# A two-layer model on one core: VectorE opens each head's sum, indices made one head later, queries two heads at a time

## The chip, the cores and the metric

The kernel runs on one core of a Trainium2 chip. The metric is the time on the device in microseconds (us). Five engines work side by side: TensorE (PE; PEld is its weight load), VectorE (DVE), ScalarE (ACT), GpSimd (POOL) and SyncE (SP). Each runs its own instructions in order and waits for others by semaphores.

## The reference

The input is x, 2048 tokens of 128 numbers, and an adjacency matrix of 2048 x 2048. Layer one is graph attention over layer-normed x with 4 heads of 32; layer two is a causal attention with 8 heads of 128, whose keys and values come out of a product-key table. Cut to what matters here:

```python
x = x + gnn(layernorm(x), adj, ...)          # e = leaky(src_i + dst_j), masked softmax, times h, layernorm
xn = layernorm(x)
q = (xn @ Wq).reshape(n, 8, 128) * 128 ** -0.5
qp = (xn @ Wq_pk)                            # two halves of 64 per head
sim = einsum('pnhd,pkhd->pnhk', qp, pk_keys) # 2 x 128 similarities per head
scores, idx = top_k(sim, 16)                 # of each half
score = scores[0][..., :, None] + scores[1][..., None, :]     # 16 x 16 sums
final_scores, pk_idx = top_k(score, 16)      # 16 rows of the table
w = softmax(final_scores)
k = einsum('nhk,nhkd->nhd', w, keys_table[ind])
v = einsum('nhk,nhkd->nhd', w, values_table[ind])
x = x + causal_softmax(q @ k.T) @ v @ Wo
```

So each token and head gathers 16 rows of a table in memory, a row being a key and a value (256 numbers), and sums them with 16 weights.

## The kernel before

Tokens are worked in 16 tiles of 128, one per partition. A tile has 8 steps, one for each head h. Every engine has its own program of the same steps, with a software pipeline written out by hand: in step h of tile t

- GpSimd (L345 to L360) waits for the head's indices (`idx_ready`), and issues 16 gathers, one for each k, into the buffer `rows[:, k]`. Ahead of every fourth it waits for `row_free`, which VectorE gives when it has used those four rows of the head before. It runs up to one head ahead of VectorE.
- VectorE sums rows 2 to 15 (`combine`, L1151), even ones into `acc`, odd ones into `acc_odd`, and adds the two at the end (`combine_end`, L1167). Between the rows stand pieces of other work: the choice for head h+2 (`choose_first` to `choose_low`, L1176 to L1234: eight largest, their places, eight more, the sums of pairs, the sixteen largest), the indices of head h+2 (`index_match` to `index_end`, L1236 to L1260), the maximum of the scores of head h-2 (`row_max`, L1287), the output of head h-3 (`add_head`, L1298) and, in tiles 0 to 7, pieces of the graph layer: logits (`graph_piece`, L1106) and the adjacency mask (`mask_quarter`, L1097).
- ScalarE starts the two sums (`start_sums`, L510: rows 0 and 1, each times its weight), normalises the weights (`weights`, L476), copies positions and exponentials of the choice (`choice_copies`, L467), does the softmax exponentials, and copies between PSUM and SBUF.
- TensorE does the graph products (tiles 0 to 7), transposes the keys of head h-1 (`keys_transpose`, L854), attends for head h-2, computes scores of head h-1, the queries of all heads (at h = 0) and the similarities of two heads at a time (at odd h).

The order of the instructions is that of the code. Tiles with equal programs run in a loop: tiles 1 to 3, 9 to 11, and 13 and 14; all others have code of their own. Buffers that bind: 16 row buffers (a ring of four quarters), two pairs of accumulators, one set of `pos`, `posx`, `pidx` and `hot` for the indices.

## Time and profile before

| | |
|---|---|
| median of 3 runs | 2714.59 us (2706.23 to 2717.08) |
| profiled execution, its own time | 2712.23 us |
| its span, first to last instruction | 2709.7 us |
| busy: PE, PEld, DVE, ACT, POOL | 1950.8, 1441.5, 2162.3, 1370.2, 2004.7 us |
| share of the span: PE, DVE, ACT, POOL | 72%, 80%, 51%, 74% |
| chain that ended last | POOL 31%, issue 21%, PE 18%, DVE 14%, ACT 8%, DMA 7% |
| granted TensorE clock, mean | 0.770 |
| memory read | 289.25 MB, 107 GB/s over the span |

The table is the page's. "Busy" is the time in which an engine executes; register, branch, semaphore and DMA-issuing instructions don't count, but GpSimd's gathers do, as it writes their descriptors itself. The "chain that ended last" goes back from the last instruction to what released each one; "issue" is time in which an engine waited for nothing that the profile shows. A "group" is all instructions of one source line, one operation and one tile; after the bar stand its busy time, the mean of one, the idle time of the engine before it, and what ended that.

### The profile page before, as it was taken

How to read it: one execution, taken by the hardware profiler on the slowest of the kernel's cores; microseconds unless marked ns; L12 is line 12 of the kernel's file. 1: busy time of each engine (PE TensorE's matmuls, PEld its weight loads, DVE VectorE, ACT ScalarE, POOL GpSimd, SP SyncE). 2: the span in 40 equal slices, each digit the busy share in tenths (PEclk: the TensorE clock that was granted, in tenths of full speed). 3: DMA queues.
4: the chain of work that ended last, by engine and by line, in shares of the span. 5: the costliest groups of instructions: out<-in, count | busy, mean ns of one | idle time of the engine just before them, and what ended most of it. 6: DMA issues, size and time to landing. Idle time of an engine off the chain costs nothing.

```text
span 2709.7 us, 38932 instructions
## 1 busy us (share of the span) xinstructions
PE 1950.8 (72%) x9094; PEld 1441.5 (53%) x9094; DVE 2162.3 (80%) x8152; ACT 1370.2 (51%) x3060; POOL 2004.7 (74%) x2056
## 2 busy tenths in 40 slices
PE   7677778778788887887655666666666776767766
PEld 5455556555566665665533444444444554555555
DVE  5888888878888888888777777787777777777774
ACT  5566566656566666666643333333334433434333
POOL 2777777777777777777777777777777777777774
PEclk8667777767777878878677777777778788788788
DMA  3334433433433433333333333333333333333332
GB/s 91 107 120 120 120 118 104 119 118 119 119 105 118 120 119 119 119 103 104 104 105 106 105 105 105 104 105 103 104 105 106 103 103 106 104 104 103 104 104 65
DMA packets 105737, 292.39 MB, mean 108 GB/s; under 512 B 33488, under 2 KB 37200, under 8 KB 103376
## 3 DMA queue, kind: packets, MB, share of 16 engines
q0 software_dynamic: 98304, 268.57, 34.4%
q1 hardware_dynamic: 6960, 21.59, 2.4%
q8 instruction: 54, 0.88, 0.1%
q14 instruction: 131, 1.07, 0.1%
q10 hardware_dynamic: 288, 0.28, 0.0%
HBM read 289.25 MB, written 1.05 MB: 107 GB/s over the span
## 4 chain that ended last, share of the span: by engine, by line
POOL 31%; issue 21%; PE 18%; DVE 14%; ACT 8%; DMA 7%; POOLq 0%; ACTq 0%; DVEq 0%; PEldq 0%
POOL rows L358 31%; DMA rows<-kv,idx 7%; PE p_o L874 6%; PE p_s L863 5%; DVE acc_odd L1160 3%; DVE acc L1160 2%; PE p_c L837 2%; DVE besti L1203 1%; ACT pt L442 1%; PE p_x L799 1%; DVE rest L1193 1%; DVE best L1198 1%; ACT L465 1%; DVE max_half L1285 1%; DVE besti L1192 1%
## 5 line engine op out<-in xcount | busy, mean ns | idle before, releaser
L358 POOL DMA_INDIRECT rows<-kv,idx x2048 | 1984.4, 969 | 652.2 <-issue 608.6
L874 PE MATMUL p_o<-pt,v 128*128 128x128 f32 x2560 | 527.5, 378 | 286.1 <-ACT pt L442 285.9
L874 PEld LDWEIGHTS p_o<-pt,v 128*128 128x128 f32 x2560 | 475.2, 281 | 336.9 <-ACT pt L442 336.9
L1160 DVE SCALAR_TENSOR_TENSOR acc<-rows,wgt,acc 128x256 f32<-128x256 f32 x896 | 429.0, 479 | 208.8 <-DMA rows<-kv,idx 101.0
L1160 DVE SCALAR_TENSOR_TENSOR acc_odd<-rows,wgt,acc_odd 128x256 f32<-128x256 f32 x896 | 426.9, 476 | 107.2 <-DMA rows<-kv,idx 100.9
L863 PE MATMUL p_s<-k_t,q_t 128*128 128x512 f32 x640 | 398.9, 764 | 29.2 <-PE p_o L874 18.2
L799 PE MATMUL p_x<-cst,prob 128*128 128x128 f32 x1280 | 255.3, 353 | 161.6 <-ACT prob L487 152.0
L442 ACT ACTIVATE pt<-p_x 128x512 f32<-128x512 f32 x560 | 316.1, 594 | 102.3 <-PE p_x L799 95.4
L837 PEld LDWEIGHTS p_c<-k_t,pt 128*128 128x128 f32 x1920 | 297.4, 237 | 48.5 <-ACT pt L442 40.7
L837 PE MATMUL p_c<-k_t,pt 128*128 128x32 f32 x1920 | 295.6, 309 | 24.7 <-ACT pt L442 24.5
L799 PEld LDWEIGHTS p_x<-cst,prob 128*128 128x128 f32 x1280 | 201.6, 184 | 182.0 <-issue 102.3
L471 ACT ACTIVATE posx<-pos 128x864 uint16<-128x864 uint32 x128 | 117.8, 921 | 341.0 <-DVE pos L1234 340.5
L863 PEld LDWEIGHTS p_s<-k_t,q_t 128*128 128x128 f32 x640 | 143.7, 245 | 187.8 <-issue 185.6
L487 ACT ACTIVATE prob<-p_s,neg_max 128x1024 f32<-128x1024 f32 (+1 forms) x224 | 192.5, 865 | 52.8 <-DVE neg_max L1291 52.6
L1285 DVE TENSOR_REDUCE max_half<-p_s 128x1 f32<-128x1024 f32 (+1 forms) x128 | 137.4, 1088 | 95.7 <-PE p_s L863 66.8
L799 PE MATMUL p_x<-cst,v 128*128 128x128 f32 x960 | 163.4, 310 | 44.8 <-issue 18.4
L799 PEld LDWEIGHTS p_x<-cst,v 128*128 128x128 f32 x960 | 132.1, 171 | 81.9 <-issue 42.0
L1115 DVE CUSTOM_DVE_ANT_0 v<-k_t,p_s 128x512 f32<-128x512 f32 x240 | 159.0, 680 | 19.1 <-ACT k_t L448 18.9
L448 ACT ACTIVATE k_t<-p_s 128x512 f32<-128x512 f32 x240 | 131.8, 601 | 48.5 <-PE p_s L831 48.1
L830 PE MATMUL p_s<-k_t 128*128 128x512 bf16 x240 | 108.5, 452 | 64.6 <-DVE umax L1115 48.4
L496 ACT ACTIVATE o_t<-p_o 128x128 f32<-128x128 f32 x128 | 35.2, 275 | 216.7 <-PEq L877 216.7
L1254 DVE TENSOR_REDUCE idx<-hot 128x16 uint32<-128x864 uint16 x128 | 132.2, 1033 | 0.2 <-DVE wrec L1251 0.2
(180 smaller groups left out, 2699.6 us busy)
## 6 DMA issues: line engine op xcount, KB each, us to landing
rows<-kv,idx POOLq DMA_INDIRECT x2048, 2.8
v<-adj SPq DMA_DIRECT2D x16, 1024.0 KB
out<-x SPq DMA_DIRECT2D x16, 64.0 KB
x<-x SPq DMA_DIRECT2D x2, 384.0 KB, 4.9
rows<-wqpk SPq DMA_DIRECT2D x1, 512.0 KB, 10.3
rows<-keys SPq DMA_DIRECT2D x1, 512.0 KB, 12.5
wq_s<-wq SPq DMA_DIRECT2D x1, 512.0 KB, 12.3
wo_s<-wo SPq DMA_DIRECT2D x1, 512.0 KB, 13.4
```

Source lines behind the costliest of these rows:

```text
L358: nc.gpsimd.indirect_dma_start(out=rows[:, k, :], out_offset=None, in_=kv, in_offset=bass.IndirectOffsetOnAxis(ap=idx[:, h, k:k + 1], axis=0),
L442: nc.scalar.activation(pt[:, n % 2, :], p_x[:, n % 2, :], ACT.Copy).then_inc(x_free, 1)
L448: nc.scalar.activation(relu[:, c % 2, :], p_l[c % 2], ACT.Relu, scale=1.0 / ALPHA - 1.0).then_inc(relu_ready, 1)
L487: nc.scalar.activation(prob[:, start:end], p_s[:, start:end], ACT.Exp, bias=neg_max[:, b:b + 1], accum_out=psum_row[:, b, i:i + 1]).then_i ...
L799: last = nc.tensor.transpose(bank[:, i * P:(i + 1) * P], source[:, (4 * g + i) * P:(4 * g + i + 1) * P], ident)
L837: blocks(u[p % 2], NT, lambda m, block_t: nc.tensor.matmul(p_c[:, 0:GD], block_t, h_all[:, m, j * GD:(j + 1) * GD], start=(m == 0), stop=( ...
L863: last = nc.tensor.matmul(bank, q_t[:, h % MH, :], k_t[:, c, h % MH, :], start=True, stop=(c < chunks - 1))
L874: blocks(prob, 4 * chunks, lambda m, block_t: nc.tensor.matmul(p_o[:, 0:P], v[:, m, h % MH, :], block_t, start=(m == 0), stop=(m == 4 * ch ...
L1115: nc.vector.tensor_tensor_reduce(u[b][:, c * BANK:(c + 1) * BANK], relu[:, c % 2, :], p_l[c % 2], 1.0, LOWEST, ALU.add, ALU.max, umax[:, c ...
L1160: ins = nc.vector.scalar_tensor_tensor(to, rows[:, k, :], wgt[:, h, k:k + 1], to, ALU.mult, ALU.add)
L1254: paired[0] = mark(nc.vector.tensor_reduce(idx[:, w, :], hot[:], AX_X, ALU.add))
L1285: return mark(nc.vector.tensor_reduce(max_half[:, i:i + 1], p_s[:, start:end], AX_X, ALU.max))
```

## The change

- `start_sums`, `weights` and `combine_end` go. VectorE multiplies row 0 by its weight into the accumulator and adds rows 1 to 15 to it. There is one accumulator per head, four in rotation (`SUMS`), instead of an even and an odd one, two each. VectorE also normalises the weights, behind the indices.
- The indices of head h+1 are made in step h, behind rows 7, 8, 9 and 10, instead of those of head h+2 behind rows 12 to 15. The last parts of the choice for head h+2 move back: the second maxima behind row 10, their places behind row 13, the pairs behind row 14, the top and the low half behind row 15.
- The maximum of the scores stands behind row 0 (in two halves, behind rows 0 and 1, where there are more than two blocks of keys), the first two logit pieces behind rows 1 and 2, the output of head h-3 behind row 3. Mask quarters: one per step, behind row 6, instead of four in each of steps 3 and 7.
- TensorE makes the queries two heads at a time in steps 0 to 3. The similarities come in steps 0, 2, 5 and 6 instead of 1, 3, 5 and 7.
- ScalarE's copies of the choice stand at the end of its step, and the root of the layer norm behind the graph's exponential.

```diff
@@ combine, VectorE
-            def combine(t, h, rows_now):
-
-                for k in rows_now:
-                    to = acc_odd[:, h % 2, :] if k % 2 else acc[:, h % 2, :]
-                    dve.wait_ge(row_in[k], nth(t, h) * 16)
-                    if k == 2:
-                        dve.wait_ge(started, nth(t, h, 2, 1))
-                    elif k > 3:
-                        dve.wait_ge(*done[k % 2])
+            def combine(t, h, k):
+
+                to = acc[:, h % SUMS, :]
+                dve.wait_ge(row_in[k], nth(t, h) * 16)
+                if k == 0:
+                    if not (isinstance(t, int) and t == 0 and h < SUMS):
+                        dve.wait_ge(kv_ready, nth(t, h) - (SUMS - BUFFERS))
+                    if weighed[0]:
+                        dve.wait_ge(dve_step, weighed[0])
+                    ins = nc.vector.tensor_scalar(to, rows[:, k, :], wgt[:, h, k:k + 1], None, ALU.mult)
+                else:
+                    dve.wait_ge(*done[0])
                     ins = nc.vector.scalar_tensor_tensor(to, rows[:, k, :], wgt[:, h, k:k + 1], to, ALU.mult, ALU.add)
...
-            def combine_end(t, h):
-                even = acc[:, h % 2, :]
-                dve.wait_ge(*done[1])
-                nc.vector.tensor_tensor(even, even, acc_odd[:, h % 2, :], ALU.add).then_inc(acc_ready, 1)
@@ index_end, VectorE
+                weighed[0] = mark(nc.vector.tensor_scalar(wgt[:, w, :], wgt[:, w, :], wrec[:, h % 2:h % 2 + 1], None,
+                                                          ALU.mult))
@@ body, ScalarE
-            def start_sums(t, h):
...
                     if h + 1 < pieces or pieces == MH:
                         graph_relu(t, h + 1, (0, 1))
-                    if choose:
-                        weights(t, h + 2)
-                    if h == 0:
-                        for b in range(2):
-                            take_c(q_t[:, 4 * b:4 * b + 4, :].rearrange("p a b -> p (a b)"), p_c[:, :],
-                                   scale=float(D) ** -0.5)
+                    if norm_now:
+                        sqrt_step()
+                    if h < MH // 2:
+                        take_c(q_t[:, 2 * h:2 * h + 2, :].rearrange("p a b -> p (a b)"), p_c[:, 0:2 * P],
+                               scale=float(D) ** -0.5)
                     if h == 5 and nxt:
                         take_c(xn2_t[:], p_c[:, 0:P])
-                    if h % 2 and (h < 4 or nxt):
-                        take_sim(t, (h + 3) // 2)
-                    if h < MH - 1 or nxt:
-                        start_sums(t, h + 1)
+                    if h in (0, 2) or nxt and h in (5, 6):
+                        take_sim(t, {0: 2, 2: 3, 5: 4, 6: 5}[h])
+                    if choose:
+                        choice_copies(t, h + 2)
@@ body, VectorE
+                    combine(t, h, 7)
+                    if follow:
+                        index_match(t, h + 1)
+                    combine(t, h, 8)
+                    if follow:
+                        index_pick(t, h + 1)
+                    combine(t, h, 9)
+                    if follow:
+                        index_sum(t, h + 1)
+                    combine(t, h, 10)
+                    if follow:
+                        index_end(t, h + 1)
                     if choose:
                         choose_second(h + 2, 0)
                         choose_second(h + 2, 1)
```

On VectorE, in tile 8, the end of step 2 and the beginning of step 3 stood like this before (the first row adds row 14 of its head). `hot`, `wrec` and `idx` belong to the indices, `max_half` and `neg_max` to the maximum of the scores, `prec` and `x` to the output of an earlier head.

```order
L1160 SCALAR_TENSOR_TENSOR acc<-rows,wgt,acc 128x256 [waits dve_step,row_in14]
L1251 RECIPROCAL wrec<-wsum 128x1 [waits wsum_ready]
L1254 TENSOR_REDUCE idx<-hot 128x16 [waits dve_step]
L1160 SCALAR_TENSOR_TENSOR acc_odd<-rows,wgt,acc_odd 128x256 [waits dve_step,row_in15]
L1260 TENSOR_SCALAR idx<-idx 128x16 [waits dve_step]
L1170 TENSOR_TENSOR acc<-acc,acc_odd 128x256 [waits row_free]
L1285 TENSOR_REDUCE max_half<-p_s 128x1 [waits s_ready] x2
L1291 TENSOR_REDUCE neg_max<-max_half 128x1 [waits dve_step]
L1303 TENSOR_TENSOR prec<-psum_row 128x1 [waits aexp_ready]
L1304 RECIPROCAL prec<-prec 128x1 [waits dve_step]
L1308 SCALAR_TENSOR_TENSOR x<-p_o,prec,x 128x128 [waits y_ready,dve_step]
L1160 SCALAR_TENSOR_TENSOR acc<-rows,wgt,acc 128x256 [waits started,row_in2,y_free]
```

The same place of the changed kernel begins with row 0 of the next head:

```order
L1204 MAX top<-prest 128x8 [waits dve_step]
L1205 MAX_INDEX pos<-top,prest 128x8 [waits dve_step]
L1133 TENSOR_SCALAR acc<-rows,wgt 128x256 [waits dve_step,kv_ready,row_in0]
L1258 TENSOR_REDUCE max_half<-p_s 128x1 [waits s_ready]
L1136 SCALAR_TENSOR_TENSOR acc<-rows,wgt,acc 128x256 [waits dve_step,row_in1]
L1258 TENSOR_REDUCE max_half<-p_s 128x1 [waits s_ready]
L1264 TENSOR_REDUCE neg_max<-max_half 128x1 [waits dve_step]
L1136 SCALAR_TENSOR_TENSOR acc<-rows,wgt,acc 128x256 [waits dve_step,row_in2]
L1136 SCALAR_TENSOR_TENSOR acc<-rows,wgt,acc 128x256 [waits dve_step,row_in3]
```

The last row of a head was followed by the last index instruction and the addition of the two accumulators; now row 0 of the next head, a TENSOR_SCALAR, comes right behind the low half of the choice, and the two halves of the maximum have a row between them. Ahead of that, in step 2 of the changed kernel, the indices of head 3 stand between rows 7 and 11:

```order
L1136 SCALAR_TENSOR_TENSOR acc<-rows,wgt,acc 128x256 [waits dve_step,row_in7]
L1210 TENSOR_TENSOR hot<-posx,iota 128x864 [waits pos_ready]
L1136 SCALAR_TENSOR_TENSOR acc<-rows,wgt,acc 128x256 [waits row_free,row_in8]
L1215 TENSOR_TENSOR hot<-hot,pidx 128x864 [waits dve_step]
L1136 SCALAR_TENSOR_TENSOR acc<-rows,wgt,acc 128x256 [waits dve_step,row_in9]
L1222 RECIPROCAL wrec<-wsum 128x1 [waits wsum_ready]
L1225 TENSOR_REDUCE idx<-hot 128x16 [waits dve_step]
L1136 SCALAR_TENSOR_TENSOR acc<-rows,wgt,acc 128x256 [waits dve_step,row_in10]
L1231 TENSOR_SCALAR idx<-idx 128x16 [waits dve_step]
L1233 TENSOR_SCALAR wgt<-wgt,wrec 128x16
L1169 MAX best<-rest 128x8 [waits dve_step] x2
L1136 SCALAR_TENSOR_TENSOR acc<-rows,wgt,acc 128x256 [waits dve_step,row_in11]
```

GpSimd waits for the TENSOR_SCALAR that writes `idx` before it issues the next head's first gather. Before, that instruction stood behind row 15, for the head after next (above).

On ScalarE the second half of step 2 of tile 4 stood like this before. `posx`, `pidx` and `wgt` are the copies of the choice, `pt` and `o_t` those of the attention, `v,gsum` is the graph's exponential, `acc` and `acc_odd` are the two started sums:

```order
L471 ACTIVATE posx<-pos 128x864 [waits top_ready]
L472 ACTIVATE pidx<-pair 128x54
L473 ACTIVATE wgt,wsum<-top,neg_top 128x16
L496 ACTIVATE o_t<-p_o 128x128 [waits ot_ready]
L455 ACTIVATE v,gsum<-v,neg_umax 128x2048 [waits u_ready]
L448 ACTIVATE k_t<-p_s 128x512 [waits l_ready] x2
L480 ACTIVATE wgt<-wgt,wrec 128x16 [waits idx_ready]
L519 ACTIVATE acc<-rows,wgt 128x256 [waits row_in0,kv_ready,w_ready]
L519 ACTIVATE acc_odd<-rows,wgt 128x256 [waits row_in1]
```

The same half step of the changed kernel, with a copy of queries (`q_t`) and one of similarities (`sim`):

```order
L446 ACTIVATE pt<-p_x 128x512 [waits pt_used,x_ready] x2
L492 ACTIVATE o_t<-p_o 128x128 [waits ot_ready]
L459 ACTIVATE v,gsum<-v,neg_umax 128x2048 [waits u_ready]
L452 ACTIVATE k_t<-p_s 128x512 [waits l_ready] x2
L434 ACTIVATE q_t<-p_c 128x256 [waits c_ready]
L434 ACTIVATE sim<-p_c 128x512 [waits c_ready,sim_free]
L475 ACTIVATE posx<-pos 128x864 [waits c_free,top_ready]
L476 ACTIVATE pidx<-pair 128x54
L477 ACTIVATE wgt,wsum<-top,neg_top 128x16
```

The normalised weights and the two started sums are gone, and the copies `posx` and `pidx` have moved to the end of the step, where they wait for the choice (`top_ready`).

## Rows read from the trace of the kernel before

**Rows 1.** The page, sections 5 and 6: gathers: count, busy, mean ns, idle; us to landing.

```profile
L358 POOL DMA_INDIRECT rows<-kv,idx x2048 | 1984.4, 969 | 652.2 <-issue 608.6
...
rows<-kv,idx POOLq DMA_INDIRECT x2048, 2.8
```

**Rows 2.** Stretches: start:end, length, busy of PE, PEld, DVE, ACT, POOL (instructions), clock, DMA.

```profile
73.17:2681.04 2607.87, 1878.04 (x8645) 1384.25 (x8645) 2112.72 (x7972) 1319.09 (x2965) 1984.38 (x2048) 0.77 0.38 110
2681.04:2709.74 28.70, 19.35 (x110) 14.16 (x110) 7.27 (x18) 9.86 (x20) 0.00 (x0) 0.88 0.03 8
```

**Rows 3.** GpSimd in order of time, the first gather: start, length, what, [idle before].

```profile
73.17 1.10 POOL L358 DMA_INDIRECT rows<-kv,idx  x1 [28.67 <-issue]
```

**Rows 4.** Waits of VectorE: who waited for whom, total us, times, longest.

```profile
DVE acc L1160 <- DMA rows<-kv,idx: 101.0, 222, 1.7
...
DVE acc L1160 <- ACT acc_odd L519: 95.2, 64, 2.8
```

**Rows 5.** VectorE in order of time, tile 10, head 7 row 15 to head 0 row 11.

```profile
1707.86 0.47 DVE L1160 SCALAR_TENSOR_TENSOR acc_odd<-rows,wgt,acc_odd 128x256 f32<-128x256 f32 x1
...
1713.30 0.69 DVE L1285 TENSOR_REDUCE max_half<-p_s 128x1 f32<-128x512 f32 x1 [3.13 <-issue]
...
1715.79 0.35 DVE L1308 SCALAR_TENSOR_TENSOR x<-p_o,prec,x 128x128 f32 x1 [1.31 <-issue]
1716.36 0.48 DVE L1160 SCALAR_TENSOR_TENSOR acc<-rows,wgt,acc 128x256 f32<-128x256 f32 x1 [0.23 <-DVE x L1308]
...
1718.07 0.48 DVE L1160 SCALAR_TENSOR_TENSOR acc<-rows,wgt,acc 128x256 f32<-128x256 f32 x1
...
1723.78 0.47 DVE L1160 SCALAR_TENSOR_TENSOR acc<-rows,wgt,acc 128x256 f32<-128x256 f32 x1
1724.16 0.48 DVE L1160 SCALAR_TENSOR_TENSOR acc_odd<-rows,wgt,acc_odd 128x256 f32<-128x256 f32 x1
```

**Rows 6.** GpSimd, that head: gather 0, gather 10, and the next head first gather.

```profile
1706.17 0.95 POOL L358 DMA_INDIRECT rows<-kv,idx  x1 [0.30 <-issue]
...
1718.75 0.95 POOL L358 DMA_INDIRECT rows<-kv,idx  x1 [0.30 <-issue]
...
1726.72 0.95 POOL L358 DMA_INDIRECT rows<-kv,idx  x1 [0.30 <-issue]
```

**Rows 7.** Groups of instructions by line (columns as on the page, section 5).

```profile
L1160 DVE SCALAR_TENSOR_TENSOR acc<-rows,wgt,acc 128x256 f32<-128x256 f32 x896 | 429.0, 479 | 208.8 <-DMA rows<-kv,idx 101.0 <-ACT acc_odd L519 95.2 <-DVE x L1308 6.4
...
L1254 DVE TENSOR_REDUCE idx<-hot 128x16 uint32<-128x864 uint16 x128 | 132.2, 1033 | 0.2 <-DVE wrec L1251 0.2
...
L1239 DVE TENSOR_TENSOR hot<-posx,iota 128x864 uint16<-128x864 uint16 x128 | 77.0, 601 | 13.7 <-ACT pidx L472 13.6
...
L1192 DVE FIND_INDEX8 besti<-best,sim 128x8 uint32<-128x128 f32 x256 | 72.7, 284 | 0.0
...
L1170 DVE TENSOR_TENSOR acc<-acc,acc_odd 128x256 f32<-128x256 f32 x128 | 54.5, 425 | 0.1
...
L1101 DVE TENSOR_SCALAR v<-v 128x512 bf16<-128x512 f32 x56 | 24.9, 445 | 0.0
```

**Rows 8.** VectorE across the jump of a loop, into tile 2, head 0.

```profile
402.43 0.48 DVE L1160 SCALAR_TENSOR_TENSOR acc_odd<-rows,wgt,acc_odd 128x256 f32<-128x256 f32 x1
...
408.11 0.69 DVE L1295 TENSOR_REDUCE neg_max<-p_s 128x1 f32<-128x512 f32 x1 [4.74 <-issue]
```

**Rows 9.** GpSimd: the first gather of that tile and head 1.

```profile
420.61 0.94 POOL L358 DMA_INDIRECT rows<-kv,idx  x1 [0.30 <-issue]
```

**Rows 10.** A long gather, and what VectorE ran as it began.

```profile
481.39 1.31 POOL L358 DMA_INDIRECT rows<-kv,idx  x1 [0.30 <-issue]
...
480.77 0.57 DVE L1101 TENSOR_SCALAR v<-v 128x512 bf16<-128x512 f32 x1
```

**Rows 11.** The end of the last sum on VectorE, and TensorE behind it.

```profile
2683.82 0.42 DVE L1170 TENSOR_TENSOR acc<-acc,acc_odd 128x256 f32<-128x256 f32 x1
...
2684.30 0.43 PE L857 MATMUL p_c<-cst,acc 128*128 128x128 f32 x1 [5.17 <-DVE acc L1170]
```

184 lines of the change are left out of this document (74 added, 110 removed).

## The prediction

> **What bounds the kernel now.** I read the page first, for the costliest group, then the order of time of that group's engine, then the stretches, and last VectorE's waits. Section 5 has 2048 gathers on GpSimd, 16 rows for each of 128 heads (16 token tiles of 8 heads). They are busy 1984.4 us, 969 ns each, and the engine was idle 652.2 us before them [rows 1]. The first starts at 73.17 us, behind 28.67 us of waiting for the first head's indices [rows 3]. That leaves 652.2 - 28.7 = 623.5 us for 2047 gaps, 0.305 us each. Of all gaps of GpSimd in the order of time, one is larger than 0.31 us, the first. So the queue never waits for an index or for a free buffer: it issues from 73.17 us to 2681.04 us back to back, and the kernel's span is
>
> 73.2 (ahead) + 1984.4 + 623.5 (the queue) + 28.7 (behind it) = 2709.8 us [rows 1 to 3].
>
> VectorE, at 80% the next candidate, is busy 2112.7 of the queue's 2607.9 us [rows 2], and it waits both for landed rows (101.0 us before the even sum, as much before the odd one) and for the two rows that ScalarE starts (95.2 us) [rows 4]. Waiting of an engine that is behind the queue is slack. What it costs the kernel is nothing, as long as GpSimd's gap stays at 0.30 us.
>
> **The change part by part, made against the profiled execution** (span 2709.7 us, its own time 2712.2 us; the median of the three runs shown is 2714.6 us, 0.09% above it). The question in each part is whether it touches one of the four terms.
>
> *The indices a head behind their choice.* This is the one part that can stop the queue. Before, step h of VectorE made the indices of head h+2 behind its rows 12 to 15, a whole head ahead of need. Now step h makes those of head h+1 behind rows 7 to 10, and GpSimd may issue row 0 of head h+1 only then. The margin has to be worked out where VectorE is late. In tile 10, head 0, VectorE waits until 1713.30 us for the scores, adds a head at 1715.79 and does row 2 at 1716.36, row 4 at 1718.07, row 10 at 1723.78 [rows 5]; GpSimd issued this head's row 0 at 1706.17 and issues the next head's at 1726.72 [rows 6]. After the change rows 0 to 3 lie ahead of or beside these waits, so row 4 takes the place of row 2, at 1716.36. From row 4 to finished indices: 7 rows at the pitch of 0.39 us (row 10 to row 11: 0.38) = 2.73; the first maxima and the first placing = row 2 to row 4 less two rows, 1.71 - 0.78 = 0.93; the second placing 0.52; the match and the pick, 0.601 each with 0.08 us overlapped, 1.04; the sum of 1.033 us with its reciprocal 1.02; the last addition 0.12. Together 6.36 us, so 1722.7 us, against 1726.7 needed: 4.0 us to spare. Where VectorE isn't late, row 10's landing sets the time: issued at 1718.75, landed 2.8 us later at 1721.6 [rows 1, 6], then 0.39 and 0.12: again over 4 us to spare. That is the ordinary head.
>
> The tightest place is the jump of a loop over tiles. Before tile 2 VectorE ends its last row at 402.8 us and then stands 4.74 us for which no releaser shows [rows 8]. After: 402.8 + 1.15 (the top and the low choice, now behind row 15) + 4.74 = 408.7; row 0 0.4, the maximum 0.6, rows 1 to 3 1.2, two logit pieces 1.2, the add 1.0 = 413.1; then 6.36 and a mask quarter of 0.35 = 419.8 us, against 420.61 us [rows 9]: 0.8 us to spare. There are five such jumps (into tiles 2, 3, 10, 11, 14). I count no loss, and 2 us for each jump head and the one after, 20 us in all, as the other end.
>
> *The choice copies at the end of ScalarE's step, the queries two heads at a time, the similarities earlier.* ScalarE used to stand at the end of its step for the indices and for row 1 of the next head (the 95.2 us on VectorE's side [rows 4]); now it stands for the last of the choice, and then copies for 1.2 us. The match needs these copies only behind row 7, some 11 us into the head. All of it lies beside the queue: 0, and the price if the cover goes is in the 20 us above.
>
> *Rows 0 and 1 on VectorE, the closing addition gone, the weights on VectorE.* One multiply of 128x256, one more multiply-add (0.39 us), a multiply of 16 numbers, less the addition (0.425 us, pitch 0.34 [rows 7]). No row shows the multiply at that size; it lies between half the 445 ns of the mask's TENSOR_SCALAR of 128x512 and the 479 ns of the multiply-add [rows 7], and I take 0.27. So VectorE gets about 0.27 + 0.39 + 0.1 - 0.34 = 0.4 us per head, 54 us in all, 83% instead of 81% of the queue's time. It had 20% idle, so 0. One accumulator instead of two: each row now waits for the row before, but a piece of other work lies between nearly all; rows 11 to 13 in late tiles lose 0.2 us each, in slack.
>
> *What VectorE does to a gather's own length.* A gather takes 0.945 us in the plain case; the mean is 0.969, so 0.024 x 2048 = 49 us of the queue are lengthenings, 0.38 us per head. The one at 481.39 us took 1.31 us, with the mask's TENSOR_SCALAR and then the index match running as it began [rows 10]. The count of two-input instructions stays (15 multiply-adds for 14 and the addition). Spread over the 22 or so such instructions of a head, one costs 0.38 / 22 = 0.017 us: the new multiply adds 128 x 0.017 = 2 us. Ends: all the 49 us gone if the new order keeps VectorE clear of each gather's start; 0.12 us per new multiply, 15 us, if it meets the worst of rows 10 a third of the time. I take +2.
>
> The page SBUF — State Buffer of the Trainium skill, section Who interferes with whom, says that a TENSOR_SCALAR in a two-port mode shuts GpSimd out for the whole instruction, while an instruction with two SBUF inputs meets only GpSimd's reads. By that rule the new multiply is worse than the addition that it replaces, which is the third rival below; the rows show single hits of 0.36 us, not how often.
>
> *Ahead and behind.* The first indices are made as before: 0. Row 0 of head 1 is needed at about 94 us; its indices come by the sum above near 89.5. Behind the queue the last sum loses the addition: 2684.30 is TensorE's start, 0.48 us after the addition's at 2683.82 [rows 11]; with it gone the transposition starts 0.45 us sooner: -0.5 us. The rest of the 28.7 us is a chain of maximum, exponential and products which nothing here touches.
>
> Sum: 0 - 0.5 + 2 = +1.5 on the span, less a little that earlier pacing may give back, which I set at -2: 2714 us at the median.
>
> **The rivals.**
> Late indices, slower. Where VectorE reaches row 4 later than 6.4 us before the next head's row 0, GpSimd waits for the difference, and nothing makes it up. For it speak the 0.8 us at the jumps, and that the maximum now has two rows among it; against it 4 us elsewhere. Ten heads at 2 us give 2734 us; from a common shortfall of 0.2 us in all heads it would be slower by 1%.
> Cleaner gathers, faster. VectorE starts each head sooner and is then held by landings, at a fixed place of the gather's period. If this takes 20 of the 49 us: 2694 us. Against it: half the instructions are only moved.
> The multiply against the queue, slower: 15 us, 2729 us.
> The change does what it seems to: if VectorE's waits for ScalarE (95.2 us) held the kernel, it would come to 2714 - 95 = 2620 us. Against it the 0.30 us gaps, all alike.
>
> **How the numbers follow.** Forecast 0.66, late indices 0.12, cleaner gathers 0.12, the multiply 0.07, waits gone 0.03. A measurement of this kernel can tell about 0.5%, 14 us, from no change. Faster: 0.12 + 0.03 = 0.15; slower 0.12 + 0.07 = 0.19; within 0.5%: 0.66. The range goes from 2697, halfway into the cleaner gathers, to 2736, over both slower cases as priced.
>
> **What would show it.** GpSimd's idle time before the gathers stays near 652 us, with every gap 0.30 us; a gap of more than that at a head's first gather, released by VectorE's index addition, shows late indices, first in heads 0 and 1 of tiles 2, 3, 10, 11 and 14. The mean gather stays at 965 to 975 ns; 960 or less is the second rival, 977 or more the third. VectorE's wait for ScalarE's rows is gone, and its wait for landed rows is no smaller. ScalarE's busy time falls and moves nothing. A first gather later than 73.2 us, or a tail over 28.7 us, would say that I misread the ends.

## The result, and the profile after

The changed kernel takes 2728.8 us (median of 5 runs, 2725.9 to 2730.2), the kernel before 2713.7 us (median of 5 runs, three of them those of the table of the kernel before): a ratio of 1.0050, 95% interval 1.0036 to 1.0064. It is slower by half a per cent, where I forecast no change (2714 us). The profiled execution took 2729.35 us, its span is 2727.5 us.

Page of the changed kernel: busy time by engine, and the groups of the gathers and of VectorE's rows.

```profile
PE 1864.5 (68%) x8974; PEld 1411.4 (52%) x9094; DVE 2232.9 (82%) x8408; ACT 1252.5 (46%) x2708; POOL 2018.0 (74%) x2056
...
L362 POOL DMA_INDIRECT rows<-kv,idx x2048 | 1997.7, 975 | 656.8 <-issue 613.1
L1136 DVE SCALAR_TENSOR_TENSOR acc<-rows,wgt,acc 128x256 f32<-128x256 f32 x1920 | 922.1, 480 | 331.8 <-DMA rows<-kv,idx 304.3
```

The gathers are busy 13.3 us more than in [rows 1] (975 for 969 ns), and the idle time ahead of them is 4.6 us more. The same place in the program divides both kernels' queues: gather 960, after which no graph piece is left. GpSimd's gathers alone, in the stretch before it and the one behind it, first of the kernel before, then of the changed one:

```profile
73.17:1302.59 1229.42, 937.00 (x961) 0.76 0.39 115
1302.59:2681.99 1379.40, 1047.37 (x1088) 0.77 0.36 104
```

```profile
73.30:1323.68 1250.38, 953.64 (x960) 0.75 0.38 114
1323.68:2699.15 1375.47, 1044.05 (x1088) 0.77 0.36 105
```

The loss, 21.0 us, is all in the graph tiles; the late tiles gained 3 to 4 us. (x961 counts one gather twice, at the edge of the stretch.) 17 of the 21 us are the gathers' own length, the rest gaps.

Not all of this is the change's. The median gather, which nothing disturbs, differs between the two profiles too (count, shortest, median and longest in ns; first the kernel before):

```profile
L358 POOL DMA_INDIRECT rows<-kv,idx x2048: 942/946/1375, 73.2 to 2680.1; - x187
L362 POOL DMA_INDIRECT rows<-kv,idx x2048: 943/949/1570, 73.3 to 2698.2; - x187
```

It is 946 or 947 ns in nine of the sixteen profiled executions and 949 in the other seven, and the ordinary gap between gathers is 0.2 ns longer in these seven: the changed kernel's and the last six experiments (extra_sums_before, rqf_swap, light_first, breaks, extra_sums_breaks, best). The kernel before is among both groups, by extra_sums_before, and so is the changed order; so this goes with the execution and not with the program. The mean of the gathers that VectorE doesn't meet (the account follows) rises by 2.7 ns, 5 us or a little more over 2048 gathers. Of the 13.3 us that leaves some 8 us for VectorE. The queue's growth of 18.0 us becomes some 12, where the medians say 15; which kind of execution the five runs of the kernel before were is not shown. In the ratios of the experiments below this plays no part, because each was run beside the kernel before.

Who held GpSimd, and what VectorE waited for, in the changed kernel (total us, times, longest):

```profile
POOL rows L362 <- issue: 613.1, 1916, 28.7
POOL rows L362 <- DVE idx L1231: 27.6, 79, 1.6
...
POOL rows L362 <- DVE acc L1136: 16.2, 53, 0.3
```

```profile
DVE acc L1136 <- DMA rows<-kv,idx: 304.3, 634, 3.4
DVE std L1115 <- ACT std L469: 33.3, 13, 4.7
DVE acc L1133 <- issue: 15.6, 7, 3.1
```

VectorE's wait for ScalarE's rows, 95.2 us in [rows 4], is gone, and a wait of 33.3 us for a square root of ScalarE is new. The index addition now holds GpSimd up to 1.6 us. In order of time only four gaps of the changed kernel are over 0.32 us, ahead of gather 1 of head 7 of tile 0 (0.96 us) and gather 0 of heads 6 of tile 1 (1.23), 2 of tile 2 and 2 of tile 3 (1.58 each): 4.1 us above the ordinary 0.305 in sum. The third of them, and what VectorE did a head earlier:

```profile
435.89 0.16 DVE L1115 RECIPROCAL std<-std 128x1 f32<-128x1 f32 x1 [4.66 <-ACT std L469]
```

```profile
448.65 0.94 POOL L362 DMA_INDIRECT rows<-kv,idx  x1 [1.58 <-DVE idx L1231]
```

And this is what a long gather looks like, VectorE and GpSimd in the changed kernel (start, length, what):

```profile
610.07 0.48 DVE L1136 SCALAR_TENSOR_TENSOR acc<-rows,wgt,acc 128x256 f32<-128x256 f32 x1
610.16 1.36 POOL L362 DMA_INDIRECT rows<-kv,idx  x1 [0.30 <-issue]
...
610.99 0.42 DVE L1074 TENSOR_SCALAR v<-v 128x512 bf16<-128x512 f32 x1
611.32 0.48 DVE L1136 SCALAR_TENSOR_TENSOR acc<-rows,wgt,acc 128x256 f32<-128x256 f32 x1
611.72 0.60 DVE L1210 TENSOR_TENSOR hot<-posx,iota 128x864 uint16<-128x864 uint16 x1
611.83 1.31 POOL L362 DMA_INDIRECT rows<-kv,idx  x1 [0.30 <-issue]
```

At 611.83 the index match had begun 0.11 us before, and this gather takes 1.31 us; an undisturbed one takes 0.946 us (kernel before). From here on I call what the gathers take beyond 0.946 us each **the lengthening**: 47.0 us before (49 in the prediction, with 0.945), 60.3 us after, for 60 graph heads 0.48 and 0.76 us a head, for 68 late heads 0.27 and 0.22. In the seven executions named above it holds 4 to 5 us (about 0.04 us a head) of gathers that are 2 to 3 ns longer throughout.

To see who causes it I took each gather and the VectorE instruction with two inputs in the tile memory (multiply-add, match, pick), or the TENSOR_SCALAR (multiply, mask), that was running as the gather began and had started up to 0.35 us earlier. In the changed kernel 325 of 2048 gathers have one, before 317, or 373 with the closing addition of the two accumulators, which has two inputs too and adds 1.9 us. The gathers without one are longer by 0.002 us each, over all sixteen profiles; in the changed kernel by 0.0037, 6.3 us in all, which are mostly the 2.7 ns of above, and for the rest gathers that met an instruction begun more than 0.35 us before. All other lengthening is in the gathers with one: 45.7 us before, 54.0 after. For the multiply-add, by the time since its start (gathers, mean lengthening in us):

| since its start | before | changed | with extra sums |
|---|---|---|---|
| 0 to 0.1 us | 86, 0.11 | 56, 0.17 | 90, 0.10 |
| 0.1 to 0.2 us | 50, 0.20 | 92, 0.21 | 133, 0.31 |
| 0.2 to 0.3 us | 99, 0.10 | 61, 0.13 | 124, 0.15 |
| sum of products | 29 us | 37 us | 69 us |

One-input instructions (MAX8, FIND_INDEX8, reductions) running as a gather began cost nothing. When VectorE is on time, its row starts 0.2 to 0.4 us into a gather, where it costs nothing either. So what counts is where in the 1.25 us period of the queue these instructions start. The count of meetings hardly changed; more of them fell on the dear moment.

### The profile page after: what moved, and what is told of

It reads as the page before. It is cut to its first block, busy times and chain, and to the rows that moved or that the text cites. A ratio compares the mean times of both kernels' runs of the same rounds, so it can differ in the third digit from the quotient of the medians.

```text
span 2727.5 us, 39073 instructions
## 1 busy us (share of the span) xinstructions
PE 1864.5 (68%) x8974; PEld 1411.4 (52%) x9094; DVE 2232.9 (82%) x8408; ACT 1252.5 (46%) x2708; POOL 2018.0 (74%) x2056
## 3 DMA queue, kind: packets, MB, share of 16 engines
q0 software_dynamic: 98304, 268.57, 33.8%
## 4 chain that ended last, share of the span: by engine, by line
POOL 34%; issue 25%; DMA 13%; PE 12%; DVE 12%; ACT 3%; POOLq 1%; DVEq 0%; ACTq 0%; PEldq 0%
POOL rows L362 34%; DMA rows<-kv,idx 13%; DVE acc L1136 7%; PE p_c L811 4%; PE p_x L773 2%; PE p_o L848 2%; PE p_s L837 1%; PE p_s L804 1%; PE p_c L741 1%; ACT k_t L452 1%; DVE best L1169 1%; ACT L469 0%; PE p_s L805 0%; DVE idx L1231 0%; DVE v L1088 0%
## 5 line engine op out<-in xcount | busy, mean ns | idle before, releaser
L1136 DVE SCALAR_TENSOR_TENSOR acc<-rows,wgt,acc 128x256 f32<-128x256 f32 x1920 | 922.1, 480 | 331.8 <-DMA rows<-kv,idx 304.3
L773 PE MATMUL p_x<-cst,prob 128*128 128x128 f32 x1280 | 283.1, 383 | 374.9 <-DVE x L1281 188.7
L848 PE MATMUL p_o<-pt,v 128*128 128x128 f32 x2560 | 463.9, 347 | 33.6 <-ACT pt L446 33.6
L848 PEld LDWEIGHTS p_o<-pt,v 128*128 128x128 f32 x2560 | 425.5, 255 | 69.9 <-ACT pt L446 69.9
L773 PEld LDWEIGHTS p_x<-cst,prob 128*128 128x128 f32 x1280 | 226.0, 202 | 394.3 <-issue 197.0
L837 PE MATMUL p_s<-k_t,q_t 128*128 128x512 f32 x640 | 339.3, 663 | 29.5 <-PE p_o L848 18.1
L811 PE MATMUL p_c<-k_t,pt 128*128 128x32 f32 x1920 | 315.3, 322 | 23.5 <-ACT pt L446 23.5
L837 PEld LDWEIGHTS p_s<-k_t,q_t 128*128 128x128 f32 x640 | 119.5, 205 | 150.3 <-issue 147.7
L831 PE MATMUL p_c<-cst,acc 128*128 128x128 f32 x128 | 49.4, 386 | 190.8 <-DVE acc L1136 152.9
L773 PEld LDWEIGHTS p_x<-cst,v 128*128 128x128 f32 x960 | 136.4, 176 | 79.1 <-issue 44.4
L459 ACT ACTIVATE v<-v,neg_umax 128x2048 f32<-128x2048 f32 x60 | 119.8, 1997 | 57.3 <-DVE neg_umax L1093 57.1
```

The lines of the kernel that those rows point to most:

```text
L773: last = nc.tensor.transpose(bank[:, i * P:(i + 1) * P], source[:, (4 * g + i) * P:(4 * g + i + 1) * P], ident)
L811: blocks(u[p % 2], NT, lambda m, block_t: nc.tensor.matmul(p_c[:, 0:GD], block_t, h_all[:, m, j * GD:(j + 1) * GD], start=(m == 0), stop=( ...
L837: last = nc.tensor.matmul(bank, q_t[:, h % MH, :], k_t[:, c, h % MH, :], start=True, stop=(c < chunks - 1))
L848: blocks(prob, 4 * chunks, lambda m, block_t: nc.tensor.matmul(p_o[:, 0:P], v[:, m, h % MH, :], block_t, start=(m == 0), stop=(m == 4 * ch ...
L1136: ins = nc.vector.scalar_tensor_tensor(to, rows[:, k, :], wgt[:, h, k:k + 1], to, ALU.mult, ALU.add)
```

## The experiments

Ratios are to the kernel before, of the same session, so experiments compare by them; the changed kernel's is 1.0050. "Queue" is from first to last gather of the profiled execution (before 2607.9, changed 2625.9 us). Theories: A, the new place of the mask's quarter; B, VectorE behind its landed rows, so that its instructions start anywhere in a gather's period; C, the new multiply; D, formed later, unbroken runs of two-input instructions. The column of the lengthening is against 0.946 us throughout: from extra_sums_before on, and in the changed kernel's 60.3, 4 to 5 us of it belong to the execution.

| kernel | median us | ratio (95%) | queue | lengthening | gaps over 0.32 us, sum above 0.305 |
|---|---|---|---|---|---|
| masks_old | 2724.4 | 1.0049 (1.0032 to 1.0066) | 2618.1 | 49.8 | 3, 7.4 |
| root_early | 2716.2 | 1.0017 (1.0005 to 1.0028) | 2605.3 | 44.4 | 0 |
| quarters | 2719.3 | 1.0026 (1.0015 to 1.0037) | 2620.3 | 54.9 | 3, 4.4 |
| extra_sums | 2769.3 | 1.0210 (1.0191 to 1.0229) | 2657.1 | 89.4 | 4, 6.7 |
| mul_twice | 2746.4 | 1.0121 (1.0105 to 1.0136) | 2640.8 | 64.9 | 9, 14.9 |
| short_match | 2706.7 | 0.9978 (0.9966 to 0.9990) | 2601.7 | 26.4 | 13, 14.2 |
| root_quarters | 2714.5 | 1.0014 (1.0005 to 1.0023) | 2605.5 | 44.5 | 0 |
| root_quarters_first | 2712.6 | 1.0003 (0.9993 to 1.0013) | 2606.2 | 43.8 | 1, 1.3 |
| extra_sums_before | 2827.1 | 1.0419 (1.0396 to 1.0442) | 2723.4 | 63.3 | 42, 98.7 |
| rqf_swap | 2722.9 | 1.0033 (1.0021 to 1.0045) | 2618.5 | 55.8 | 1, 1.3 |
| light_first | 2717.8 | 1.0015 (1.0004 to 1.0027) | 2614.7 | 45.8 | 4, 7.5 |
| breaks | 2725.3 | 1.0033 (1.0021 to 1.0045) | 2616.6 | 49.3 | 6, 5.9 |
| extra_sums_breaks | 2753.5 | 1.0137 (1.0118 to 1.0156) | 2644.9 | 74.5 | 8, 9.1 |
| best | 2711.5 | 0.9981 (0.9968 to 0.9993) | 2604.6 | 43.1 | 0 |

**The mask's quarters back in their old places.** In the body of VectorE:

```diff
-                    masks = pieces == MH
+                    masks = pieces == MH and (h == GH - 1 or h == MH - 1)
-                    if masks:                      # behind row 6
-                        mask_quarter(g, int(h < GH), h % GH)
+                    # quarters 0 to 3 behind rows 9, 12, 13, 14
```

> The changed kernel with the mask's four quarters of 128x512 back in heads 3 and 7, behind rows 9, 12, 13 and 14, instead of one quarter behind row 6 of every head of the graph tiles; all else stays. In the changed kernel's profile the gathers are 13.3 us longer in sum than before, and the growth stands in the graph tiles, in the gathers of rows 9 to 11 (0.11 us each there, 0.02 before). Theory A, the placing of the mask: the quarter behind row 6 pushes the rows and the match that follow onto the start of a gather. Then the lengthening falls from 0.76 back to about 0.5 us per graph head, 60 heads, -15 us: 2714 us. Theory B, VectorE behind the landed rows (it starts its row wherever it happens to be, so a fixed share of its two-input instructions meets a gather's start): the quarters' place matters only through the adjacency load that the last quarter releases, which delays rows in heads 3 and 7 by about 3 us; moved from row 6 to row 14 it touches fewer rows, -2 to -6 us: 2725 us. Theory C, the new multiply of row 0 is what lengthens the gathers: 0, 2729 us.

The ratio didn't move (1.0049). The profiled execution has 10.5 us less lengthening (5 of them by its undisturbed gather) and 3.3 us more of large gaps, and in it are 27 gathers over 1.45 us, for 5. Theory A's 15 us are refuted as a time; the place only rearranges which gathers are met.

**ScalarE's root early.**

```diff
+                    if norm_now:
+                        sqrt_step()
                     if h < pieces:
                         graph_exp(t, h)
                     if h + 1 < pieces or pieces == MH:
                         graph_relu(t, h + 1, (0, 1))
-                    if norm_now:
-                        sqrt_step()
```

> The changed kernel with ScalarE's square root for the graph's output taken ahead of the exponential and the next piece's two relus of that head (as before the change) instead of behind them; all else stays. In the changed kernel VectorE waits 33.3 us for it, 13 times, up to 4.7 us, and then starts the next head 6 us behind its landed rows; the four gaps of GpSimd over 0.32 us (4.1 us above the usual 0.30 in sum) stand behind such a head. Theory B (VectorE behind the landed rows, and so at random phases of the gathers): the wait falls under 10 us, the four gaps go (-4 us), and the lengthening in graph heads falls by about 0.1 us per head (-4 to -6 us): 2720 us. Theory A (placing of the mask) and theory C (the new multiply): only the gaps go, 2725 us. If late indices have nothing to do with the root, 2729 us.

Two thirds of the loss go with this one edit: ratio 1.0017, about 9 us (0.0033 of 2711). The four gaps are gone, and the group reads:

```profile
L362 POOL DMA_INDIRECT rows<-kv,idx x2048 | 1981.8, 968 | 658.3 <-issue 615.1
```

Its idle time is not smaller, because in this execution the first gather started at 79.2 us, not 73.3; between the gathers it is 623.6 us, as before the change. The lengthening fell by 16 us, in the late tiles too (0.22 to 0.15 us a head), where this edit changes nothing that VectorE does. About 5 of the 16 us are the undisturbed gather, 946 ns here and 949 in the changed kernel's profile, and with them some 3 of the 4.6 us that fell in the late tiles. The time agrees with B (2720 us or less), not with A or C (2725 us).

**The adjacency in four loads.** When the mask's last quarter is made, SP loads 1 MB, and the rows that are gathered then land late. In the changed kernel this hits row 9 of heads 3 and 7:

```profile
654.53 0.48 DVE L1136 SCALAR_TENSOR_TENSOR acc<-rows,wgt,acc 128x256 f32<-128x256 f32 x1 [3.43 <-DMA rows<-kv,idx]
```

Cut to the loads of the loop (each part has a semaphore of its own, which the mask's quarter waits for):

```diff
-                        sp.wait_ge(adj_free, 2 * t + g)
-                        sp.dma_start(adj_s, adj_v[:, 2 * t + g, :]).then_inc(adj_in, 16)
+                        for c in range(4):
+                            cols = slice(c * BANK, (c + 1) * BANK)
+                            sp.wait_ge(adj_free, 8 * t + (4 * g - 9 + c))
+                            sp.dma_start(adj_s[:, cols], adj_v[:, 2 * t + g, cols]).then_inc(adj_part[c], 16)
```

> The changed kernel with the next adjacency tile loaded in four pieces of 128x512, each released by the mask quarter that read that part, one per head, instead of 1 MB at once when the fourth quarter is made (behind row 6 of heads 3 and 7). Theory B: the 3 us by which rows from row 9 on land late in heads 3 and 7 become under 1 us per head, VectorE is less behind in those heads and the one after, and the lengthening falls by 3 to 6 us: 2724 us. Theories A and C: 0, 2729 us. Against it could go four smaller loads that each meet gathers' rows: +3 us.

VectorE's longest wait for rows falls from 3.4 to 2.3 us and the ratio to 1.0026 (-6.5 us), as B said. Its reason isn't shown: the lengthening falls by 5.4 us, but that is the difference of the undisturbed gather; the gathers that met an instruction of VectorE hold 54.2 us of it, for 54.0 in the changed kernel, and VectorE is as far behind. The gaps for late indices stayed.

```profile
DVE acc L1141 <- DMA rows<-kv,idx: 303.5, 640, 2.3
DVE std L1120 <- ACT std L475: 23.6, 13, 5.8
```

**Harmless work, to shift the phase.**

```diff
                     combine(t, h, 0)
+                    if not pieces:
+                        dve.wait_ge(*done[0])
+                        for _ in range(2):
+                            link(nc.vector.tensor_reduce(prest[:, 0:TOPK], hot[:], AX_X, ALU.add))
```

> The changed kernel with two extra reductions of 128x864 to 128x16 (1.03 us each, one input, into a tile that is unused then) on VectorE behind row 0 of every head of the late tiles 8 to 15 (64 heads), where VectorE otherwise idles 4 to 5 us per head and stands only 0.3 us behind the landed rows. This kind of instruction has lengthened no gather in either profile. Theory B: VectorE is now about 2 us behind for rows 1 to 6, so that their multiply-adds start anywhere in a gather's period; about a quarter of them meets a gather's start at 0.15 to 0.2 us each, 0.04 us per row: the lengthening of late heads rises from 0.22 to about 0.45 us, +15 us: 2743 us, with no gap over 0.32 us. If only the kinds and numbers of two-input instructions matter (theories A and C): 0, 2729 us. If VectorE gets too late for the indices, gaps of GpSimd ahead of a head's row 0 would show it, which none of the theories expects.

It cost 43 us by the ratios, far more than expected. GpSimd by the same two stretches:

```profile
74.13:1317.67 1243.54, 944.97 (x960) 0.76 0.39 114
1317.67:2731.20 1413.53, 1081.79 (x1088) 0.75 0.36 102
```

All of it is in the late tiles, where the gathers are 37.7 us longer (1081.8 for 1044.1), with one gap over 0.32 us there. No instruction that harms gathers was added. The 50 gathers over 1.45 us hold 33.8 us; one of them, with VectorE beside it:

```profile
1974.25 0.60 DVE L1210 TENSOR_TENSOR hot<-posx,iota 128x864 uint16<-128x864 uint16 x1
1974.77 0.48 DVE L1136 SCALAR_TENSOR_TENSOR acc<-rows,wgt,acc 128x256 f32<-128x256 f32 x1
1975.17 0.60 DVE L1215 TENSOR_TENSOR hot<-hot,pidx 128x864 uint16<-128x864 uint16 x1
```

```profile
1974.88 1.71 POOL L362 DMA_INDIRECT rows<-kv,idx  x1 [0.30 <-issue]
```

The gather begins 0.11 us into the multiply-add, the pick follows without a pause, and the gather is held through both: 0.76 us more. The same collision comes back, mostly at gather 11 (37 of the 50, and 0.40 us a head on average); that the heads of a stage are alike would explain it. This is the strongest evidence for the phase; that B put it at a third (15 us) is its miss.

**The multiply twice.**

```diff
+                    link(nc.vector.tensor_scalar(to, rows[:, k, :], wgt[:, h, k:k + 1], None, ALU.mult))
                     ins = nc.vector.tensor_scalar(to, rows[:, k, :], wgt[:, h, k:k + 1], None, ALU.mult)
```

> The changed kernel with the multiply of row 0 done twice into the same accumulator (128 more TENSOR_SCALARs of 128x256, the second waits for the first). Theory C (the third rival of the prediction: this multiply lengthens the gathers): what one such instruction per head cost comes once more, +13 to +15 us: 2743 us. Theory B (VectorE's phase): the multiply takes 0.46 us, VectorE is later by up to that for rows 0 to 3 and even again after; in the changed kernel only 9 of 20 gathers that met this multiply were lengthened, by 1.2 us in all. So +1 us directly and +2 to +5 by the shift: 2733 us. Its gathers' mean stays under 979 ns.

The time is C's (2746 for 2743 us), its mechanism for the most part is not. The lengthening grew by 4.6 us, some 10 when each gather is held against the undisturbed one of its own profile; of these 5 us stand in gathers that met a multiply (112, for 37 in the changed kernel), where C had 13 to 15. The gaps over 0.32 us grew by 10.8 us, with the index addition holding GpSimd up to 4.3 us:

```profile
L362 POOL DMA_INDIRECT rows<-kv,idx x2048 | 2002.3, 978 | 673.3 <-issue 617.2
```

```profile
POOL rows L362 <- DVE idx L1232: 36.7, 85, 4.3
```

A second multiply makes VectorE later, and then the indices are late. B's size was wrong too (2733). The single time without the trace would have settled on the wrong cause. Over all profiles a gather that meets a 128x256 multiply is 0.05 to 0.07 us longer, one that meets a multiply-add of the same size at the same age 0.10 to 0.23.

The multiply itself is held by gathers. Two of the changed kernel, one that starts 0.52 us into a gather and one that starts 0.77 us into it:

```profile
1609.04 0.95 POOL L362 DMA_INDIRECT rows<-kv,idx  x1 [0.30 <-issue]
1609.56 0.55 DVE L1133 TENSOR_SCALAR acc<-rows,wgt 128x256 f32<-128x256 f32 x1
...
1649.24 0.95 POOL L362 DMA_INDIRECT rows<-kv,idx  x1 [0.30 <-DVE acc L1136]
1650.01 0.35 DVE L1133 TENSOR_SCALAR acc<-rows,wgt 128x256 f32<-128x256 f32 x1
```

Of the multiplies of all profiles that start 0.45 to 0.65 us into a gather, 1073, 1005 take over 0.40 us, 0.50 on average, and most end about 0.1 us behind the gather; all 590 that start in its first 0.40 us or from 0.70 to 1.15 us take 0.33 to 0.37. The multiply-add takes 0.48 us on average at either place (0.46 to 0.49 in the first). So the 0.44 us of the mean multiply are 0.35 of its own and the rest a wait for GpSimd.

On the page SBUF — State Buffer of the Trainium skill, section Who interferes with whom, a TENSOR_SCALAR in a two-port mode locks GpSimd out for the whole instruction, or is locked out if GpSimd was first, and a two-input instruction meets only its reads. The mask's TENSOR_SCALAR of 128x512 agrees in size (0.15 to 0.23 us per gather met in its first 0.2 us), and the multiply agrees in that the gather under way holds it, by 0.15 us on average; a gather that begins behind a multiply loses 0.07 us at most. Of two-input instructions the rows show that they hold a gather that begins under them, and no other.

**Match and pick for two ranks.** The first two positions instead of 16 (`hot[:, 0:n]`, n = 2) in the loop's `index_match` and `index_pick`. The other 14 ranks keep the rows of an earlier choice, so this kernel leaves out a part of the work and its output is not the reference's.

> The changed kernel with the index match and the pick (128x864, 0.60 us each, two inputs) made for two of the 16 ranks only, in every head but the first two; the other 14 rows of a head are then those of an earlier choice, so this output is not the reference's. It takes about 1.05 us of VectorE's work and the two longest two-input instructions out of each head. By the gathers that the match or the pick met in the changed kernel, 14 us of the 60 us of lengthening are theirs: an account by kind of instruction alone gives -14 us: 2715 us. Theory B: with 1 us less work VectorE also catches up with the landed rows within a graph head, so that its multiply-adds start 0.2 to 0.4 us into a gather, where they did no harm: the lengthening falls from 60 to 30 us or less: 2699 us or less.

The lengthening fell by 33.9 us, to 26.4 (some 28 without the 5 us of the execution), where the account by kind gives 14: the multiply-adds' share fell as well, from 38 to 25 us. B had said so, but not for B's reason: in tiles 1 to 6 VectorE was 2.6 us behind its rows on average, for 1.7 in the changed kernel (how this is read follows below). It caught up nowhere, and its instructions met the gathers at cheaper moments all the same. The mean gather is the shortest of all:

```profile
L362 POOL DMA_INDIRECT rows<-kv,idx x2048 | 1963.8, 959 | 672.6 <-issue 616.1
```

But the time (2706.7) missed B's 2699: 13 gaps give 14.2 us back. With a quicker queue, VectorE stands longer for ScalarE's root (44.7 us for 33.3, up to 6.7) and, at the maximum of graph heads, for TensorE's scores (27.4 us for 13.5), and the indices behind come late. That is the next limit.

**Both cures, and with the mask's quarter first.** root_quarters is the two edits above together; root_quarters_first also calls the mask's quarter ahead of `choose_place(h + 2, 1)`.

> Both cures at once on the changed kernel: ScalarE's root ahead of the graph's exponential (alone 2716 us) and the adjacency loaded in four pieces (alone 2719 us). Theory B: both act by bringing VectorE back to its landed rows, so they add: 2729 - 13 - 10 = 2706 to 2712 us, no gap over 0.32 us, lengthening about 38 us. If the mask's quarters or the multiply were the cause, the sum would be no better than the one cure: 2716 us.

> As the kernel with both cures, and the mask's quarter ahead of the second placing behind row 6 instead of behind it. A row's multiply-add starts some 0.25 us into a gather when VectorE is on time; the quarter (0.42 us) then runs from 0.65 to 1.07 us of the gather's 1.25 us period and is out when the next gather begins, where behind the placing it starts at about 1.25 us, just as the next gather begins (13 gathers that met it so were longer by 0.2 us each in the changed kernel). Theory B with its phases: 1 to 4 us faster than the kernel with both cures: 2706 us. If only the number of such instructions counts: the same as that kernel.

1.0014 is no better than the root alone (1.0017) within the intervals; the cures don't add in time. The third edit brings 1.0003: the interval reaches the kernel before, and its step of 3 us lies within the two intervals.

**The same extra sums in the kernel before** (behind row 2 of late heads).

> The kernel before the change with the same two extra reductions (128x864 to 128x16, 1.03 us each, one input, unused result) on VectorE behind row 2 of every head of tiles 8 to 15. In the changed kernel they cost 36 us or more, nearly all of it in the own length of the gathers of these tiles. Theory B (it is the phase at which VectorE's two-input instructions start against the gathers, not the change's parts as such): here too the gathers of the late heads get longer, from 0.27 us per head to 0.4 to 0.8 us, with few gaps over 0.32 us: 2711 + 10 to 35 us, 2730 us. If the lengthening needed the new multiply or the new order, the gathers would stay as they are: 2711 us.

The lengthening of the late heads rose from 0.27 to 0.51 us, 16 us in all and about 12 when the longer undisturbed gather (949 ns here) and one single gather of 3.26 us are left out. That is without the new multiply or the new order: B holds in its direction. The time rose by 114 us, which no theory had:

```profile
73.44:1302.61 1229.17, 936.53 (x961) 0.77 0.39 116
1302.61:2796.83 1494.22, 1064.17 (x1088) 0.76 0.34 96
```

```profile
POOL rows L358 <- DVE acc_odd L1160: 146.0, 162, 6.4
```

```profile
DVE max_half L1285 <- PE p_s L863: 180.2, 62, 4.7
DVE acc L1160 <- ACT acc_odd L519: 97.5, 63, 2.9
```

Here GpSimd waits for rows to come free: VectorE is 8 to 12 us behind its rows in late heads, and still stands 2.9 us a head at its maximum for TensorE's scores and 1.5 us for the rows that ScalarE starts. I read these waits as a loop through VectorE itself: what it ends later, they begin later; no run cuts the loop to show it. But of 132 us of added work 114 came back as time, so the 20% idle that I read as slack was mostly none. The changed kernel, with row 0 ahead of the maximum and no wait for ScalarE's rows, takes the same extra work with 6.7 us of large gaps, 4.1 of which it had before.

**The order of the head's start.** rqf_swap puts the first logit piece behind row 0 and the maximum behind row 1 in graph heads; light_first puts the first maxima and placings behind rows 0 to 2 and piece, maximum, piece and the added head behind rows 3 to 5.

> The kernel with both cures and the mask's quarter ahead of the second placing (2712.6 us), and in heads of the graph tiles the first logit piece behind row 0 and the maximum behind row 1, instead of the other way round. In those heads VectorE waited up to 3.7 us at the maximum for TensorE's scores, with 15 rows behind it. Theory B: the scores have one row more time, VectorE is 0.5 us less late in rows 1 to 6 of graph heads, lengthening -2 to -4 us: 2709 us. If the piece then waits for ScalarE's relu as long as the maximum waited for the scores: 2713 us.

> The kernel with both cures (2714.5 us), and in heads of the graph tiles (all but a tile's head 6) the work that waits for nobody, the first maxima and both placings, behind rows 0 to 2, and what waits for TensorE and ScalarE, the first logit piece, the maximum, the second piece and the added head, behind rows 3 to 5; the mask's quarter stands behind row 6 alone. Theory B: VectorE no longer stands at rows 1 and 2 for scores (it does for 1 to 4 us per head), is within 1 us of the landed rows for most of a graph head, and the lengthening in graph heads falls from 0.57 to about 0.35 us, -13 us: 2701 us. If the maximum is needed early by ScalarE's and TensorE's chain, the wait comes back further down (at the added head or at the pieces of rows 11 and 12) and it stays at 2714 us or is slower.

Both miss (light_first leaves head 6 of each graph tile in the order of rqf_swap). How far VectorE is behind can be read as the time from a gather's start to its row's multiply-add, less 2.8 us for the landing. On average over the rows of tiles 1 to 6 that is 1.7 us in the changed kernel, 1.3 in root_quarters_first and 1.2 in rqf_swap. So the swap made VectorE no later, and yet the lengthening rose from 43.8 to 55.8 us, by some 8 us without the execution's share, and the time by some 8 us. "The less behind, the shorter the gathers" is false as a rule; B must be cut down to the phase itself. short_match says the same from the other side. In light_first the waiting came back behind rows 11 and 15, for ScalarE's roots of the layer norms (18.1 and 14.4 us), and VectorE was as far behind as in the changed kernel.

**One-input instructions between.** The longest gathers shared the pattern above: multiply-add, then match, pick or mask without a pause. Hence theory D, and this edit:

```diff
                         index_match(t, h + 1)
+                    if choose:
+                        choose_second(h + 2, 0)
                     combine(t, h, 8)
                     if follow:
                         index_pick(t, h + 1)
+                    if choose:
+                        choose_second(h + 2, 1)
```

(and both taken out from behind row 10).

> The changed kernel with the two second maxima (MAX8 of 128x128, one input, some 0.25 us each) moved from behind row 10 to behind the match (row 7) and behind the pick (row 8), nothing else. Work and its amount stay, and VectorE is as late as before or a little later. Theory D (a gather that begins inside an unbroken run of two-input instructions is held until the run ends): the run multiply-add, match, multiply-add, pick, multiply-add is cut into pieces of two; the 30 gathers over 1.30 us, 12.5 us of lengthening in the changed kernel, come down by half or more: -5 to -8 us: 2722 us. Theory B (only the instruction that runs as the gather begins counts): no change, 2729 us.

> The kernel with two extra reductions behind row 0 of late heads (2769 us, lengthening 89.4 us), and the two second maxima behind the match and the pick. There 50 gathers took over 1.45 us and hold 33.8 us of the lengthening, each with the multiply-add running as it began and the pick right behind it. Theory D: with a maximum between, such a gather is let go after the first piece: none or few over 1.45 us, lengthening down by 20 to 30 us: 2745 us. Theory B: the same instructions meet the same gathers, 89 us and 2769 us, but for chance by the shifted phase.

Half right. On the changed kernel the lengthening fell by 11.0 us and the ratio by 0.0017, some 5 us, but not by D's way: gathers over 1.30 us became 40, from 29. Where the run had been hit most, 50 gathers over 1.45 us became 19, the lengthening fell by 15 us, or 20 without the execution's share (20 to 30 expected), and the time by some 20 (1.0210 to 1.0137). A pair is left that holds a gather as before (multiply-add, then pick: 1.71 us). What the traces show of it: of gathers that began 0.1 to 0.2 us into a multiply-add, those with a one-input instruction next are longer by 0.20 us (90 gathers of extra_sums, 82 of the changed kernel at 0.21), those with the match or the pick next by 0.71 (28 of extra_sums). That isn't a rule: over the fifteen profiles with full match and pick 119 gathers began so, of which 52 were held for 0.67 us or more and 67 for 0.26 or less; in the changed kernel itself none of 5 was held. What decides between the two stays open.

**All together.** Root early, four loads, the maxima between, and the mask's quarter between FIND_INDEX8 and MATCH_REPLACE8 of the second placing.

> The changed kernel with four edits: ScalarE's root ahead of the graph's exponential, the adjacency in four loads, the second maxima behind the match and the pick, and the mask's quarter between the index search and the replacement of the second placing, so that no two-input instruction or TENSOR_SCALAR stands next to another there. The first two alone gave 2714.5 us with 44.5 us of lengthening, 12.5 of it in 26 gathers over 1.30 us. Theory D: those fall away by most, lengthening 32 us: 2703 us. Theory B: 2713 us.

```profile
73.55:1307.08 1233.53, 940.88 (x961) 0.77 0.40 115
1307.08:2678.17 1371.09, 1039.62 (x1088) 0.77 0.37 105
```

2711.5 us against 2715.9 of the kernel before beside it, ratio 0.9981 (0.9968 to 0.9993): slightly faster than both kernels, and by 19 us than the changed one. D expected 2703 and 32 us of lengthening and got 43.1, some 38 without the execution's share; 14 gathers over 1.45 us remain, as this one:

```profile
270.12 0.47 DVE L1141 SCALAR_TENSOR_TENSOR acc<-rows,wgt,acc 128x256 f32<-128x256 f32 x1
270.47 1.46 POOL L368 DMA_INDIRECT rows<-kv,idx  x1 [0.30 <-issue]
270.51 0.60 DVE L1217 TENSOR_TENSOR hot<-posx,iota 128x864 uint16<-128x864 uint16 x1
```

## Why the prediction was wrong, point by point

- *GpSimd's queue bounds the kernel, ahead and behind of it nothing changes*: held. First gather 73.17 and 73.30 us; behind the last 28.70 and 28.37 us (-0.5 forecast).
- *VectorE's effect on a gather's own length, +2 with -2 given back*: this is the step that failed. It measured +13.3 us, of which some 5 are in all gathers alike and go with the execution; the 8 that are left, and the 13, lie inside the bounds that I wrote down (-49 to +15) but not at my 0. I priced it per instruction, 0.38 us a head over 22 instructions, as if each bore a fixed share. The price hangs on when the instruction starts within the gather's period: none or 0.2 us for the same multiply-add. A change that moves all of them redraws every phase, and the graph tiles drew worse (0.48 to 0.76 us a head), the late tiles better (0.27 to 0.22). [Rows 10] showed such a meeting, and I misread it: the mask's TENSOR_SCALAR (480.77, 0.57 us) had ended at 481.34, 0.05 us before that gather began at 481.39, and what ran was the match, begun 0.13 us before (`481.26 0.59 DVE L1239 TENSOR_TENSOR hot<-posx,iota`). The mask had itself been held by the gather ahead (0.57 us for its usual 0.41, begun 0.63 us into it). So the 0.12 us per new multiply at the bad end were taken from another instruction. That the phases of this one order are what cost the 8 us is an account of its meetings, which extra_sums supports and no run proves for the change alone.
- *Late indices, 0*: measured 4.1 us in four gaps, none at the five jumps where I had looked. I checked the indices against VectorE's own order and the scores, and missed a moved step of ScalarE: its root for the graph's output now stands behind an exponential and two relus, VectorE waits 33.3 us for it, and starts the heads behind it 6 to 8 us behind. The copies and queries on ScalarE were indeed hidden; this one was not.
- *VectorE +0.4 us a head, off the path*: in the queue it is busy 2183.7 us for 2112.7, 0.55 us a head; the multiply takes 0.44 us, not 0.27: 0.35 when no gather holds it, the rest waiting for one. On the path it was not by its amount. mul_twice shows how near it is: one more of them costs 19 us by the ratios.
- *VectorE's 20% idle is slack*: wrong for the kernel before, by extra_sums_before; it didn't bear on this change's time.
- *The rivals*: the third (the multiply against the queue) named the right term and nearly its price, 15 us, with the wrong instruction: meeting the multiply explains 1.4 us of the 13.3. The first (late indices) holds for 4.1 us. Root_early, which takes away a wait and not an instruction, recovers about 9 of the 14 to 15 us.
- *The time*: 2728.8 us is inside the range, whose upper end was there for rivals that didn't come in the way I priced them. That the third rival's 2729 us is the measured time, and that the range covers it, is luck as far as the mechanism goes.

What stays open: which phases a given order will draw. extra_sums, rqf_swap, light_first and best missed the forecast lengthening by 11 to 15 us (the last three by 4 to 6 us less without the execution's share), and no run fixed the phase on purpose. Open too is why some executions have a longer undisturbed gather.
